# A two-phase kernel on one core: the preparation of the redone steps moved to the seam of the phases, another filling of the pipeline, 11 warm-up rounds, and the end's work dealt out anew

## Chip, cores and metric

One NeuronCore of a Trainium2 chip. The metric is the device time of one execution in microseconds, as the median of the runs. The kernel is compared with a changed version of itself.

## What is computed

Input x is (4, 128, 128, 128): 4 images, 128 channels, 16,384 positions each, all fp32. The first layer works on each position alone (its transposed twin gives the same, so out2 = out1), the second is a recurrence along the positions.

```python
t = ln(x)                                     # over the 128 channels; twice in a row
att = (sigmoid(y1) * y1) @ W_out.T            # y1 = ln(t)
t = t + att
wht = ln(t) @ W_whiten.T                      # the affine part of ln0, ln1, ln2 is kept
k = relu(wht @ W_key.T) ** 2                  # 512 hidden
t = t + sigmoid(wht @ W_recep.T) * (k @ W_value.T)
x = x + 2 * t                                 # x' below
# second layer: 4 rows (images) of 16384 positions
Wx = ln(x') @ W.T                             # then normalised over all positions: mean, var
def step(yt, wx_t):
    yt = sigmoid(wx_t + yt @ V.T)             # one position after the other
    return yt, yt
out = x' + ys
```

## The kernel before

**Layout.** The 65,536 columns are cut into L = 64 steps of NC = 1,024 columns: column c of step s is position c * 64 + s of its row, so a step holds 4 groups (G, one per image) of CH = 256 columns. Two tiles of N = 512 columns make a step (TPS = 2), 128 tiles in all (NT).

**Phase 1** computes x' and w_x = W' x' tile by tile. Every engine runs its own `step(base, m)`: m counts the steps of a software pipeline 11 deep, and inside, n0 = m, n1 = m - 1, ... are the tiles that this step works on, each with its semaphore waits. `phase1` writes 15 steps out, loops over unrolled fours, and writes the rest out. One tile's way at the start: VectorE takes the statistics of the loaded tile (LN "0", L556, L562); GpSimd adds epsilon (L934) and raises to the power -1/2 (L938) for LN "0" of tile n0 and LN "1" of the tile before it in one operation of 2 x 4 columns; VectorE makes the shift (L618), ScalarE normalises to xn (L838), GpSimd multiplies by g0 and adds b0, which gives t0 (L949, L952), VectorE takes the statistics of t0 (LN "1"). So the power of tile n0 waits for the statistics of t0 of tile n0 - 1. ScalarE then makes u (L845), TensorE turns it (L394), and so on through the hidden layer (L399 to L401, three fp32r products for one) to x' and w_x, which SP stores in HBM. The reciprocal deviations that scale w_x go through GpSimd's rs_b (L965), a transposition on VectorE (L599) and the rows `rs_rows` in HBM. Before the phase, VectorE waits for `ln0_rows` and scales g0 (L693), and makes products' weights inside its steps 1 and 2 (`prepare_products`, `prepare_halves`); GpSimd waits for the scaled g0 and TensorE for all prepared weights ahead of their first step.

**Seam.** The last two tiles take their scale from a diagonal (`late_diag`, L699) that TensorE spreads over the partitions (L492). Then the moments of w_x give bn_scale and bn_bias (L713 to L721).

**Phase 2** is the recurrence with all 16,384 / 64 = 256 stretches of an image side by side: first WARM = 12 rounds over the last steps of each stretch give a start state (`warm_y`), then 64 steps. In a round, for each of 4 groups, TensorE makes V y (L496), VectorE adds scale * w_x in PSUM (`argument`, L726), ScalarE takes the sigmoid (`state`, L885). At the end the last state must equal the one that the warm-up gave, within TOL = 2^-21, in every element; VectorE computes a flag, and if it is 0, every engine computes the 16,384 steps one after another instead. GpSimd adds each state to x' (L983), two halves a step, and SP stores it (L359) and loads what comes SLOTS = 18 steps later; the last 12 steps' w_x have a buffer of their own (`tail`).

**Redone steps.** For the 17 steps in REDO (19, 21, ..., 51) w_x is not loaded: TensorE spreads the step's row of reciprocal deviations over the partitions (`spread`, L509, four products with a one-hot column `row_pick`), VectorE multiplies x' by it (`scaled`, L741), TensorE applies W' scaled by bn_scale (L526) beside V y (L527), and ScalarE reads PSUM directly (L896). The rows are loaded by SP at the end of phase 1 (L346), cut to fp32r parts by VectorE after step 1 (L756) and 2 (L760); the scaled weights are made after steps 2 to 8 (L515, L764, L765, L518).

**End.** GpSimd's sums run to step 63. VectorE makes the difference of the last states (L776), its square, the comparison, the minimum (L782), TensorE turns that, VectorE writes the flag (L786).

## Time and profile before

| | us |
|---|---|
| median of 3 runs | 1541.49 |
| the runs | 1541.41, 1541.49, 1543.02 |
| the profiled execution: its time | 1542.79 |
| its span (first to last instruction) | 1541.0 |
| TensorE busy | 1481.9 (96%) |
| VectorE busy | 1360.2 (88%) |
| ScalarE busy | 1339.1 (87%) |
| GpSimd busy | 1132.6 (73%) |

All times in a view count from the start of the span. PE is TensorE, PEld its weight loads, DVE VectorE, ACT ScalarE, POOL GpSimd, SP SyncE, and a q behind the name is the engine's sequencer. L949 is line 949 of the kernel before; "arena<-arena,ln_rows" names what an instruction writes and reads. In square brackets stands the idle time of the engine before it and what ended it. A row of a timeline may merge several instructions (x4); the time in it then runs from the first start to the last end.

### The profile page before, as it was taken

What the parts mean: (1) busy time and instruction counts of PE and PEld (TensorE: products, weight loads), DVE (VectorE), ACT (ScalarE), POOL (GpSimd) and SP (SyncE); (2) the same over time, 40 slices, a digit from 0 to 9 for tenths busy, and PEclk for the clock granted to TensorE, in tenths of its full rate; (3) what the DMA queues carried; (4) which work ended last, traced back from release to release, by engine and by line L of the source; (5) the groups of instructions that cost most, each with busy time, mean ns of one, the idle gap of its engine ahead of it and who ended that gap; (6) DMA issues with size and microseconds to landing.
All of it is one profiled execution on the core that took longest, in us unless ns stands there. A gap on an engine that the chain in (4) does not pass through costs nothing.

```text
span 1541.0 us, 33330 instructions
## 1 busy us (share of the span) xinstructions
PE 1481.9 (96%) x6592; PEld 1026.0 (67%) x6592; DVE 1360.2 (88%) x5724; ACT 1339.1 (87%) x2742; POOL 1132.6 (73%) x1055
## 2 busy tenths in 40 slices
PE   4999999999999999999999999999999999889995
PEld 2666666666666666666666666666666666467783
DVE  4799999999999999999999999999999986796549
ACT  3899999999999999999999999999999987576555
POOL 5777777777777777777777777777777773269888
PEclk9999999999999999999999999999999999999998
DMA  2345455554555555554555555666665553699997
GB/s 95 126 142 160 159 157 164 164 163 151 156 156 156 161 164 164 158 152 159 154 156 163 164 163 177 206 209 212 212 200 191 183 178 125 236 337 418 418 405 290
DMA packets 126949, 296.73 MB, mean 193 GB/s; under 512 B 21620, under 2 KB 21748, under 8 KB 126904
## 3 DMA queue, kind: packets, MB, share of 16 engines
q1 hardware_dynamic: 126184, 295.39, 58.1%
q10 hardware_dynamic: 720, 0.86, 0.2%
q8 instruction: 14, 0.23, 0.1%
q14 instruction: 31, 0.25, 0.1%
HBM read 194.98 MB, written 101.20 MB: 192 GB/s over the span
## 4 chain that ended last, share of the span: by engine, by line
PE 92%; DVE 2%; ACT 2%; issue 1%; POOL 1%; DMA 0%; SPq 0%; DVEq 0%; POOLq 0%; ACTq 0%
PE bank L415 28%; PE bank L394 11%; PE bank L399 10%; PE bank L401 10%; PE bank L400 10%; PE bank L406 7%; PE bank L465 7%; PE bank L496 6%; PE bank L526 2%; PE bank L527 2%; ACT tail L885 1%; PE bank L509 1%; DVE ln_rows L776 1%; POOL rs_a L938 0%; DMA arena<-rs_rows 0%
## 5 line engine op out<-in xcount | busy, mean ns | idle before, releaser
L415 PE MATMUL bank<-arena,value_T 128*128 128x512 f32 x1024 | 481.4, 592 | 0.4 <-DVE arena L687 0.4
L949 POOL TENSOR_TENSOR arena<-arena,ln_rows 128x512 f32<-128x512 f32 x128 | 165.0, 1289 | 240.4 <-ACT arena L838 240.4
L556 DVE BATCH_NORM_STATS2 st<-arena 128x6 f32<-128x128 f32 x1536 | 317.1, 273 | 8.3 <-POOL arena L952 8.3
L399 PE MATMUL bank<-y_hi,key_lo 128*128 128x512 f32 x512 | 324.0, 633 | 0.0
L415 PEld LDWEIGHTS bank<-arena,value_T 128*128 128x128 f32 x1024 | 183.9, 190 | 133.9 <-issue 122.6
L394 PE MATMUL bank<-ident,arena 128*128 128x128 f32 x1536 | 233.7, 275 | 13.7 <-ACT arena L845 12.0
L838 ACT ACTIVATE arena<-arena,shift,rs_a 128x128 f32<-128x128 f32 x512 | 209.8, 482 | 21.1 <-DVE shift L618 18.9
L394 PEld LDWEIGHTS bank<-ident,arena 128*128 128x128 f32 x1536 | 188.3, 143 | 51.5 <-ACT arena L845 15.5
L938 POOL TENSOR_TENSOR rs_a<-veps_a,neg_half 128x8 f32<-128x8 f32 x129 | 211.4, 1639 | 14.5 <-POOL veps_a L934 6.6
L965 POOL TENSOR_TENSOR rs_b<-veps_b,neg_half 128x8 f32<-128x8 f32 x130 | 214.2, 1647 | 10.3 <-POOL veps_b L957 0.2
L845 ACT ACTIVATE arena<-arena,shift,rs_a 128x128 f32<-128x128 f32 x512 | 210.0, 483 | 4.4 <-DVE shift L632 4.4
L401 PE MATMUL bank<-y_hi,key_hi 128*128 128x512 f32 x512 | 201.9, 394 | 0.0
L400 PE MATMUL bank<-y_lo,key_hi 128*128 128x512 f32 x512 | 201.6, 394 | 0.0
L952 POOL TENSOR_TENSOR arena<-arena,ln_rows 128x512 f32<-128x512 f32 x128 | 165.0, 1289 | 10.1
L945 POOL TENSOR_TENSOR arena<-arena 128x512 f32<-128x512 f32 x128 | 164.1, 1282 | 7.0 <-PE bank L465 4.8
L556 DVE BATCH_NORM_STATS2 ste<-bank 128x6 f32<-128x128 f32 x512 | 114.1, 285 | 42.6 <-PE bank L394 39.3
L406 PEld LDWEIGHTS bank<-small_T,arena 128*128 128x128 f32 x1024 | 136.2, 194 | 15.0 <-ACT arena L866 4.3
L829 ACT ACTIVATE y_hi<-arena 128x512 fp32r<-128x512 f32 x128 | 80.8, 631 | 74.5 <-issue 52.2
L406 PE MATMUL bank<-small_T,arena 128*128 128x128 f32 x1024 | 138.0, 279 | 2.7 <-ACT arena L866 2.6
L400 PEld LDWEIGHTS bank<-y_lo,key_hi 128*128 128x128 f32 x512 | 98.2, 192 | 60.8 <-issue 60.3
L399 PEld LDWEIGHTS bank<-y_hi,key_lo 128*128 128x128 f32 x512 | 97.7, 191 | 60.9 <-issue 60.4
L465 PE MATMUL bank<-arena,wf_T 128*128 128x512 f32 x254 | 130.1, 593 | 1.2 <-DVE arena L611 1.2
(155 smaller groups left out, 3061.9 us busy)
## 6 DMA issues: line engine op xcount, KB each, us to landing
arena<-rs_rows SPq DMA_DIRECT2D x130, 512.0 KB, 4.9
arena<-in_x_t SPq DMA_DIRECT2D x128, 256.0 KB, 4.7
arena<-in_x_c SPq DMA_DIRECT2D x128, 256.0 KB, 5.2
x_prime<-arena SPq DMA_DIRECT2D x128, 256.0 KB, 2.1
w_x<-arena SPq DMA_DIRECT2D x128, 256.0 KB, 4.9
ahead<-x_prime SPq DMA_DIRECT2D x40, 512.0 KB, 6.3
out<-ahead SPq DMA_DIRECT2D x40, 512.0 KB, 7.2
arena<-x_prime SPq DMA_DIRECT2D x24, 512.0 KB, 8.6
```

Of the source, the lines that this page charges most:

```text
L394: mm = pe.transpose(bank[:, j * C:(j + 1) * C], tile[:, j * C:(j + 1) * C], ident[:, :])
L399: pe.matmul(bank, lo, m_hi, start=True, stop=False)
L400: pe.matmul(bank, hi, m_lo, start=False, stop=False)
L401: return pe.matmul(bank, hi, m_hi, start=False, stop=True)
L406: mm = pe.matmul(bank[:, j * C:(j + 1) * C], tile[:, j * C:(j + 1) * C], weights, start=True, stop=True)
L415: return pe.matmul(p_kv[:, :], value_T[:, j * C:(j + 1) * C], hid[j], start=(j == 0), stop=(j == HB - 1))
L465: pe.matmul(p_wx[:, :], wf_T[:, :], xp[n6 % 2], start=True, stop=True).then_inc(wx_mm, 1)
L556: s_ = dve.bn_stats(st[k][:, 6 * j:6 * j + 6], tile[:, j * C:(j + 1) * C])
L838: s_ = act.activation(xn[:, j * C:(j + 1) * C], x_tok[n0 % 2][:, j * C:(j + 1) * C], ACT.Identity, bias=shift0[:, j:j + 1], scale=rs_a[n0 ...
L845: s_ = act.activation(u[:, j * C:(j + 1) * C], t0[n1 % 2][:, j * C:(j + 1) * C], ACT.Identity, bias=shift1[:, j:j + 1], scale=rs_a[(n1 + P ...
L938: pool.tensor_tensor(rs_a[n0 % 2][:, :], veps_a[:, :], neg_half[:, :], ALU.pow).then_inc(rs_a_ok, 1)
L965: pool.tensor_tensor(rs_b[:, 0:2 * BLK], veps_b[:, :], neg_half[:, :], ALU.pow).then_inc(rs_b_ok, 1)
```

## The change

- The power of the first 8 tiles (FILL) is taken in two operations of 4 columns, LN "0" as soon as its own statistics are there (`rs_0_ok`), LN "1" after it. VectorE scales g0 inside its step 0 (`prepare_rows`); GpSimd and TensorE wait for what VectorE prepares just ahead of the first use.
- The rows of the redone steps: GpSimd clears their place in step NT, SP loads them in step NT + 4, ScalarE cuts them after phase 1, GpSimd subtracts. `row_pick` is made at the start.
- W' for them is turned at the end of phase 1, copied by ScalarE, scaled by GpSimd, turned back after step 1, copied by VectorE after step 4. VectorE also makes `less` = -identity there.
- `spread` makes two products of 512 columns instead of four of 256.
- WARM is 11; the buffer `tail` keeps 12 steps (TAIL), and REDO is the same.
- The end: TensorE makes the differences (identity times the last state, plus `less` times warm_y) and the last step's sum in PSUM; ScalarE squares the first and copies the second out; VectorE makes the sum of step 62 and compares each group; GpSimd stops after step 61. SP stores step 62, then 63, then 61, and waits for a store only where it loads into the place.

```diff
-    WARM = 12
+    WARM, TAIL = 11, 12
...
-    REDO = list(range(SLOTS + 1, L - WARM, 2))
+    REDO = list(range(SLOTS + 1, L - TAIL, 2))
     LN_EPS = 1e-5
+    FILL = 8
...
+        def filling(base, n):
+
+            return isinstance(base, int) and 0 <= base + n < FILL
...
-        wf, diag, wfs_T = (value_T[:, k * C:(k + 1) * C] for k in range(3))
+        wf, wfs_T, less = (value_T[:, k * C:(k + 1) * C] for k in range(3))
...
+            def load_rows():
+
+                sp.wait_ge(rows_zero, 1)
+                raw = rs_rows.rearrange("(n k c) -> n k c", k=2, c=N)
+                for t in range(TPS):
+                    first = TPS * REDO[0] + t + PAIR_B
+                    rows = raw[first:first + 2 * TPS * (len(REDO) - 1) + 1:2 * TPS, 1, :]
+                    for at in (0, SQ):
+                        sp.dma_start(rse_rows[t][at:at + len(REDO), :], rows).then_inc(rse_raw, 16)
...
+                if m == NT + 4:
+                    load_rows()
                 n = m - 10 - 3
-                if n % TPS == TPS - 1 and L - WARM <= n // TPS < L:
+                if n % TPS == TPS - 1 and L - TAIL <= n // TPS < L:
...
-            sp.wait_ge(rse_split, 1)
-            raw = rs_rows.rearrange("(n k c) -> n k c", k=2, c=N)[2 * REDO[0] + PAIR_B:2 * (REDO[-1] + 1) + PAIR_B, 1, :]
...
-            for s in range(L):
-                sp.wait_ge(added, TPS * (s + 1))
+            for s in list(range(L - 3)) + [L - 2, L - 1, L - 3]:
+                if s == L - 1:
+                    sp.wait_ge(end_act, G + TPS)
+                elif s == L - 2:
+                    sp.wait_ge(added_dve, TPS)
+                else:
+                    sp.wait_ge(added, TPS * (s + 1))
                 sp.dma_start(columns(out, s), xp_step(s)).then_inc(out_done[s % 4], 16)
-                if s + SLOTS < L - WARM and s + SLOTS not in REDO:
+                if s + SLOTS < L - TAIL and s + SLOTS not in REDO:
                     for g in range(G):
...
                 e = s - 2
-                if e >= 0:
+                if e >= 0 and e + SLOTS < L:
                     sp.wait_ge(out_done[e % 4], 16 * (e // 4 + 1))
-                if e >= 0 and e + SLOTS < L:
...
+                if is_tile(base, n3, 0):
+                    pe.wait_ge(dve_prep, 13)
...
-            pe.wait_ge(dve_prep, 13)
...
+            pe.wait_ge(relu_ok[1], NT)
+            pe.transpose(banks[4][:, 0:C], wf_T[:, :], ident[:, :]).then_inc(wf_turned, 1)
...
-                for g in range(G):
-                    at = g * CH % N
-                    mm = pe.matmul(rse_spread(i, g), row_pick[:, i:i + 1].to_broadcast([RP, C]), rse_parts[g * CH // N][:, at:at + CH],
-                                   start=True, stop=True)
+                for t in range(TPS):
+                    mm = pe.matmul(banks[4 + 2 * (i % 2) + t][:, :], row_pick[:, i:i + 1].to_broadcast([RP, C]),
+                                   rse_parts[t], start=True, stop=True)
...
                 if s == 2:
-                    pe.transpose(banks[6][:, 0:C], wf_T[:, :], ident[:, :]).then_inc(wf_turned, 1)
-                if s == 6:
-                    pe.wait_ge(diag_ok, 2)
-                    pe.matmul(banks[7][:, 0:C], wf[:, :], diag[:, :], start=True, stop=True).then_inc(wfs_mm, 1)
+                    pe.wait_ge(wf_scaled, 1)
+                    pe.transpose(banks[7][:, 0:C], wf[:, :], ident[:, :]).then_inc(wfs_mm, 1)
...
-                        pe.wait_ge(rse_split, 2)
-                        pe.wait_ge(rse_cut, 2 * TPS)
+                        pe.wait_ge(picked, 1)
+                        pe.wait_ge(rse_split, TPS)
                     spread(REDO.index(s + 4))
+
+            pe.wait_ge(wfs_ok, 2)
+            pe.wait_ge(redo_ok, G * len(REDO))
+            for g in range(G):
+                pe.wait_ge(y_ok[g], WARM + L)
+                pe.matmul(banks[4 + g][:, 0:CH], ident[:, :], group(wx_step(L - 1), g), start=True, stop=False)
+                pe.matmul(banks[4 + g][:, 0:CH], less[:, :], warm_y[g], start=False, stop=True).then_inc(end_mm, 1)
+            pe.wait_ge(xp_in[(L - 1) % SLOTS], 16 * ((L - 1) // SLOTS + 1))
+            for t in range(TPS):
+                pe.matmul(banks[t][:, :], ident[:, :], xp_step(L - 1)[:, t * N:(t + 1) * N], start=True, stop=False)
+                pe.matmul(banks[t][:, :], ident[:, :], wx_step(L - 1)[:, t * N:(t + 1) * N], start=False, stop=True).then_inc(end_mm, 1)
...
+            def prepare_rows():
+                dve.wait_ge(rows_ready, 16)
+                dve.tensor_scalar(g0_row, g0_row, KAPPA, None, ALU.mult).then_inc(dve_prep, 1)
...
-                    wait(dve, rs_a_ok, base + n1 + 1)
+                    if filling(base, n1):
+                        wait(dve, rs_0_ok, base + n1 + 1)
+                    else:
+                        wait(dve, rs_a_ok, base + n1 + 1)
...
+                if is_tile(base, n0, 0):
+                    prepare_rows()
...
-                if s == 1:
-                    dve.wait_ge(rse_raw, 16 * 2 * TPS)
-                    for t in range(TPS):
-                        dve.tensor_copy(rse_parts[t], rse_rows[t]).then_inc(rse_cut, 1)
-                if s == 2:
-                    for t in range(TPS):
-                        dve.wait_ge(rse_cut, t + 1)
-                        dve.tensor_tensor(rse_parts[t][SQ:RP, :], rse_rows[t][SQ:RP, :], rse_parts[t][SQ:RP, :].bitcast(f32),
-                                          ALU.subtract).then_inc(rse_cut, 1)
-                if s == 3:
-                    dve.wait_ge(wf_turned, 1)
-                    dve.tensor_copy(wf[:, :], banks[6][:, 0:C]).then_inc(diag_ok, 1)
-                    dve.tensor_scalar(diag[:, :], ident[:, :], bn_scale[:, 0:1], None, ALU.mult).then_inc(diag_ok, 1)
-                if s == 8:
+                if s == 4:
                     dve.wait_ge(wfs_mm, 1)
                     dve.tensor_copy(wfs_T[:, :], banks[7][:, 0:C]).then_inc(wfs_ok, 1)
+                    dve.tensor_scalar(less[:, :], ident[:, :], -1.0, None, ALU.mult).then_inc(wfs_ok, 1)
                 if s + 2 in REDO:
...
+            dve.wait_ge(xp_in[(L - 2) % SLOTS], 16 * ((L - 2) // SLOTS + 1))
+            for t in range(TPS):
+                for g in range(t * G // TPS, (t + 1) * G // TPS):
+                    dve.wait_ge(y_ok[g], WARM + L - 1)
+                half = xp_step(L - 2)[:, t * N:(t + 1) * N]
+                dve.tensor_tensor(half, half, wx_step(L - 2)[:, t * N:(t + 1) * N], ALU.add).then_inc(added_dve, 1)
             for g in range(G):
-                dve.wait_ge(y_ok[g], WARM + L)
-            for g in range(G):
-                dve.tensor_tensor(group(diff, g), group(wx_step(L - 1), g), warm_y[g], ALU.subtract).then_inc(compared, 1)
+                dve.wait_ge(end_act, g + 1)
+                dve.tensor_scalar(group(diff, g), banks[4 + g][:, 0:CH], TOL * TOL, None, ALU.is_le).then_inc(compared, 1)
             dve.wait_ge(compared, G)
-            dve.tensor_tensor(diff[:, :], diff[:, :], diff[:, :], ALU.mult).then_inc(compared, 1)
-            dve.wait_ge(compared, G + 1)
-            dve.tensor_scalar(diff[:, :], diff[:, :], TOL * TOL, None, ALU.is_le).then_inc(compared, 1)
-            dve.wait_ge(compared, G + 2)
             dve.tensor_reduce(agree_all[:, :], diff[:, :], AX.X, ALU.min).then_inc(agreed, 1)
...
+            act.wait_ge(rse_raw, 16 * 2 * TPS)
+            act.wait_ge(hid_mm[3], NT)
+            for t in range(TPS):
+                act.activation(rse_parts[t], rse_rows[t], ACT.Copy).then_inc(rse_cut, 1)
...
+            act.wait_ge(wf_turned, 1)
+            act.wait_ge(kv_mm, NT)
+            act.activation(wf[:, :], banks[4][:, 0:C], ACT.Copy).then_inc(wf_ok, 1)
...
+            for g in range(G):
+                act.wait_ge(end_mm, g + 1)
+                act.activation(banks[4 + g][:, 0:CH], banks[4 + g][:, 0:CH], ACT.Square).then_inc(end_act, 1)
+            for t in range(TPS):
+                act.wait_ge(end_mm, G + t + 1)
+                act.activation(xp_step(L - 1)[:, t * N:(t + 1) * N], banks[t][:, :], ACT.Copy).then_inc(end_act, 1)
...
-                if live(base, n0, PAIR_A):
+                if filling(base, n0):
+                    wait(pool, aggr_ok["0"], base + n0 + 1)
+                    wait(pool, rs_a_ok, base + n0)
+                    pool.tensor_tensor(veps_a[:, 0:BLK], variances(mv_a)[:, 0:BLK], eps_a[:, 0:BLK], ALU.add).then_inc(var_0, 1)
+                    wait(pool, var_0, base + n0 + 1)
+                    wait(pool, xn_ok, base + n0 - 1)
+                    wait(pool, u_ok, base + n0 - 1 - PAIR_A)
+                    pool.tensor_tensor(rs_a[n0 % 2][:, 0:BLK], veps_a[:, 0:BLK], neg_half[:, 0:BLK], ALU.pow).then_inc(rs_0_ok, 1)
+                    wait(pool, aggr_ok["1"], base + n0 - PAIR_A + 1)
+                    pool.tensor_tensor(veps_a[:, BLK:2 * BLK], variances(mv_a)[:, BLK:2 * BLK], eps_a[:, BLK:2 * BLK], ALU.add).then_inc(var_a, 1)
+                    wait(pool, var_a, base + n0 + 1)
+                    pool.tensor_tensor(rs_a[n0 % 2][:, BLK:2 * BLK], veps_a[:, BLK:2 * BLK], neg_half[:, BLK:2 * BLK], ALU.pow).then_inc(rs_a_ok, 1)
+                elif live(base, n0, PAIR_A):
...
+                if is_tile(base, n0, 0):
+                    pool.wait_ge(dve_prep, 2)
...
+                if is_tile(base, n0, NT):
+                    pool.memset(ln0_rows[:, :], 0.0).then_inc(rows_zero, 1)
 
             pool.wait_ge(pool_prep, 14)
-            pool.wait_ge(dve_prep, 2)
+            pool.tensor_tensor(row_pick[:, :], ident[0:RP, 0:len(REDO)], ident[0:RP, SQ:RP], ALU.add).then_inc(picked, 1)
...
-            pool.memset(ln0_rows[:, :], 0.0).then_inc(rse_split, 1)
+            pool.wait_ge(rs_b_ok, NT + PAIR_B)
+            for t in range(TPS):
+                pool.wait_ge(rse_cut, t + 1)
+                wait(pool, rse_split, t)
+                pool.tensor_tensor(rse_parts[t][SQ:RP, :], rse_rows[t][SQ:RP, :], rse_parts[t][SQ:RP, :].bitcast(f32),
+                                   ALU.subtract).then_inc(rse_split, 1)
+            pool.wait_ge(rse_split, TPS)
             pool.wait_ge(bn_dve, 6)
             pool.tensor_tensor(bn_small[:, 1:2], bn_small[:, 0:1], neg_half[:, 0:1], ALU.pow).then_inc(bn_pool, 1)
-
-            pool.tensor_tensor(row_pick[:, :], ident[0:RP, 0:len(REDO)], ident[0:RP, SQ:RP], ALU.add).then_inc(rse_split, 1)
-
-            for s in range(L):
+            pool.wait_ge(bn_ready, 1)
+            pool.wait_ge(wf_ok, 1)
+            pool.tensor_tensor(wf[:, :], wf[:, :], bn_scale[:, 0:1].to_broadcast([C, C]), ALU.mult).then_inc(wf_scaled, 1)
+
+            for s in range(L - 2):
                 pool.wait_ge(xp_in[s % SLOTS], 16 * (s // SLOTS + 1))
```

## Rows read from the trace of the kernel before

**Rows 1.** The page, part 4: the chain that ended last, by line

```profile
PE bank L415 28%; PE bank L394 11%; PE bank L399 10%; PE bank L401 10%; PE bank L400 10%; PE bank L406 7%; PE bank L465 7%; PE bank L496 6%; PE bank L526 2%; PE bank L527 2%; ACT tail L885 1%; PE bank L509 1%; DVE ln_rows L776 1%; POOL rs_a
```

**Rows 2.** Busy time by stretch: us, then each engine's busy us (instructions), TensorE's clock, DMA's share, GB/s

```profile
52.00:62.00 10.00, 8.91 (x42) 6.02 (x41) 7.12 (x32) 10.00 (x22) 6.64 (x7) 1.00 0.29 107
102.00:202.00 100.00, 100.00 (x454) 68.47 (x453) 93.99 (x422) 94.04 (x193) 75.24 (x70) 1.00 0.51 158
1395.00:1503.50 108.50, 108.22 (x492) 86.63 (x491) 55.30 (x145) 64.43 (x144) 96.06 (x79) 1.00 1.02 414
```

**Rows 3.** Timeline of the first 30 us: start us, us, engine, line, operation

```profile
0.75 0.39 SPq L293 DMA_DIRECT2D arena<-in_x_t  x1
...
6.01 0.43 DVE L693 TENSOR_SCALAR ln_rows<-ln_rows 128x512 f32<-128x512 f32 x1 [3.69 <-DMA ln_rows<-in_ln_rows]
...
8.21 1.67 POOL L938 TENSOR_TENSOR rs_a<-veps_a,neg_half 128x8 f32<-128x8 f32 x1
...
13.17 1.27 POOL L952 TENSOR_TENSOR arena<-arena,ln_rows 128x512 f32<-128x512 f32 x1
...
16.30 1.66 POOL L938 TENSOR_TENSOR rs_a<-veps_a,neg_half 128x8 f32<-128x8 f32 x1
```

**Rows 4.** SP's loads of in_x_t (L293) up to 6 us: the first and the second

```profile
DMA to landing us min/median/max: 3.3/4.3/5.3
```

**Rows 5.** Timeline from 28 to 75 us

```profile
41.16 1.64 POOL L938 TENSOR_TENSOR rs_a<-veps_a,neg_half 128x8 f32<-128x8 f32 x1
...
44.38 0.76 PE L399 MATMUL bank<-y_hi,rec_lo 128*128 128x512 f32 x1 [1.52 <-DVE y_lo L628]
```

**Rows 6.** GpSimd's groups by shape, 1240 to 1345 us: mean ns behind the busy us

```profile
L938 POOL TENSOR_TENSOR rs_a<-veps_a,neg_half 128x8 f32<-128x8 f32 x4 | 6.6, 1638 | 0.3
...
L962 POOL TENSOR_TENSOR rs_b<-veps_b,neg_half 128x4 f32<-128x4 f32 x2 | 2.0, 1018 | 0.2
```

**Rows 7.** VectorE's timeline at the seam, 1326 to 1336 us

```profile
1327.56 2.38 DVE L699 TENSOR_SCALAR arena<-ident,rs_b 128x128 f32<-128x128 f32 x8
```

**Rows 8.** Timeline from 1358 us, and ScalarE's from 1374.5 us

```profile
1360.38 1.70 ACT L885 ACTIVATE ahead<-bank,bn_bias 128x256 f32<-128x256 f32 x4 [0.15 <-DVE bank L726]
...
1366.95 1.74 DVE L760 TENSOR_TENSOR y_lo<-ln_rows,y_lo 17x512 fp32r<-17x512 f32 x1
...
1370.62 1.00 DVE L765 TENSOR_SCALAR value_T<-ident,bn_scale 128x128 f32<-128x128 f32 x1
...
1376.46 1.70 ACT L885 ACTIVATE ahead<-bank,bn_bias 128x256 f32<-128x256 f32 x4 [0.24 <-DVE bank L726]
```

**Rows 9.** Chain of work in order of time, from 1130 and from 1200 us

```profile
1130.24 0.23 PE bank L400
...
1131.82 1.72 PE bank L415 x4
...
1375.40 18.44 PE bank L496 x80
...
1404.83 0.66 PE bank L509 x4
...
1410.99 0.66 PE bank L509 x4
```

**Rows 10.** Timelines of ScalarE, GpSimd and VectorE at the end

```profile
1503.63 21.45 ACT L885 ACTIVATE tail<-bank,bn_bias 128x256 f32<-128x256 f32 x48 [0.48 <-DVE bank L726]
...
1509.62 24.56 POOL L983 TENSOR_TENSOR ahead<-ahead,tail 128x512 f32<-128x512 f32 x20
...
1525.21 10.25 DVE L776 TENSOR_TENSOR ln_rows<-tail,zero_warm 128x256 f32<-128x256 f32 x4 [0.64 <-ACT tail L885]
...
1537.49 1.22 DVE L782 TENSOR_REDUCE agree_all<-ln_rows 128x1 f32<-128x1024 f32 x1
...
1539.48 0.14 DVE L786 CAST agree_i<-agree_f 1x1 int32<-1x1 f32 x1
```

**Rows 11.** The output stores (L359) from 1525 us

```profile
DMA to landing us min/median/max: 2.6/2.6/2.6
```

33 lines of the change are left out of this document (16 added, 17 removed).

## The prediction

> **What bounds the kernel now.** I read the chain of work that ended last first, since it says which engine sets the end: TensorE for almost all of it, with short pieces of VectorE, ScalarE and GpSimd [rows 1]. The busy time by stretch cuts this up [rows 2]: in the steady part of the first phase TensorE is busy 100 of 100 us, so nothing done on another engine there counts. What can be won lies at the edges: the filling of the pipeline, the seam between the phases (the drain), the rounds of the recurrence, and the last 16 us. Each has a limit of its own, so I read each in the timeline of its engines.
>
> The filling is one chain. Tile 0's power ends at 9.88, its second sum (t0) at 14.44: 4.56 us for shift, normalisation and two GpSimd operations. The next power, behind the statistics of that t0, runs from 16.30 to 17.96 [rows 3]. That is 8.1 us a tile, and 8.3 a tile from the second power to that of tile 4 at 41.16, where the first hidden products on TensorE start at 44.38 [rows 5]. From 52 us on ScalarE is busy 10 of 10 us, then TensorE [rows 2].
>
> The recurrence goes in rounds of four groups. A plain round takes 18.44 / 10 = 1.84 us in the chain [rows 9], 1.79 at the end (21.45 / 12) [rows 10]. Between the states of steps 1 and 6 pass 16.08 us instead of 9.3: 6.8 us are lost there [rows 8]. A pair of a redone and a plain step takes 6.16 us, all of it TensorE [rows 9].
>
> At the end the last state is there at 1525.08, but VectorE's first difference, with both inputs in SBUF, took until GpSimd's last sum at 1534.18; four take 10.25 us. The flag is written at 1539.62 [rows 10] and the span ends at 1541.0, 1.4 us later. I call 1525.08 the point C; the span now ends at C + 15.9.
>
> **The change part by part.**
>
> *Filling.* Tile 0's statistics stood behind the scaling of g0, which waits for the row load until 6.01. Now they wait for their own tile alone: issued at 0.75, landed 3.3 us later [rows 3, 4], at 4.05. Statistics to power takes 1.86 as from 14.44 to 16.30. The power itself is on 4 columns: 1.02 us instead of 1.64 [rows 6]. So it ends at 4.05 + 1.86 + 1.02 = 6.9, t0 at 11.5: 2.9 us earlier. The scaling of g0 then lies under that power. For the next tiles the normaliser doesn't wait for the statistics of t0 any more: after t0 GpSimd needs 0.28 + 1.02 before the 4.56, a period of 5.9 instead of 8.1. But VectorE prepares the weights in these two steps, and the second half waits for TensorE's products, which hardly move. I take 1.0 of the possible 2.2 for tile 1 and nothing for tile 2 (bounds 0 and 3). From tile 3 on GpSimd also has rs_b's power between: 0.28 + 1.65 + 0.28 + 1.02 + 4.56 = 7.8 against 8.3, half a us for each of two tiles. The price of the split is a second power of 1.02 and an addition of 0.28, which lie under ScalarE's normalisation; if that cover were gone they'd cost 0.65 a tile. After tile 4 ScalarE and TensorE are full and nothing more is gained. Sum 2.9 + 1.0 + 1.0 = 4.9, which all of the first phase passes on, since TensorE has no idle time to absorb it. Bounds 3.5 to 6.5. The first waits of TensorE and GpSimd that move later, and row_pick at the start (GpSimd idles until 8 there), are worth 0.
>
> *Drain.* The four row loads take SP some 1.5 us of issuing after step NT+4; behind them stand one tail load and the store of one w_x tile, and behind those SP waits for the next transposed rows, so 0. The memset goes into a gap of GpSimd, ScalarE's two copies and TensorE's transposition into theirs, and GpSimd's scaling of wf lies under the first rounds. What can cost is GpSimd's two splits, 1.2 us each like its sums [rows 10], which now start when the last rs_b is done. The same power releases the second half of VectorE's L699 group, SBUF to SBUF, eight in 2.38 us [rows 7], that the last tile waits for. If VectorE is first, nothing is lost; if GpSimd is first, one or two splits are waited for, 1.3 to 2.1 (the second partly runs beside what is left of the group). VectorE has no wait on top of the power's, GpSimd has; I take 0, bounds 0 and +2.1.
>
> *One warm-up round less:* 1.85 us.
>
> *Steps 1 to 5.* The casts, the subtractions (L760, 1.74 for 17 partitions) and a copy leave VectorE's queue. What stays is a copy from PSUM and one tensor_scalar on ident (`less`), now after step 4. Its like, L765, took 1.00 [rows 8], of which some 0.7 was waiting for GpSimd, as the L699 group of the same form takes 0.3 for one [rows 7]. But GpSimd's sums now run without pause from step 0 at 2.46 a step (20 in 24.56 us [rows 10]) against rounds of 1.85, so at step 4 it has 2 or 3 halves queued. At the end, with a queue like that, the difference was not let in between two sums, but waited for all of them [rows 10]. Lower bound: it gets in at the next boundary, 1.0 + 0.2 + the shift of the round, 1.4 in all. Upper bound: it waits for the sums of steps 3 and 4, 4.7. I take 3.0, since L765 itself met no such queue and the difference did. So 6.8 - 3.0 = 3.8 gained, bounds 2.1 and 5.4.
>
> At this place the trace and a rule part. The trace has one operation that waited through eight sums of GpSimd [rows 10]. The Trainium skill (SBUF — State Buffer, Who interferes with whom) says that whoever issues first has the shared ports "for the whole instruction", which would let VectorE in after one; the sum would then be 1.6 us better.
>
> *Spreads.* Two matmuls of 512 columns for four of 256. The four take 0.66, a 512-column one of the same type 0.23 [rows 9]. By that rate the four are 0.46 of columns, and 0.2 lies at the switches to and from them, once per spread either way: 2 x 0.23 + 0.2 = 0.66. I take 0 for 17 of them. If the count of instructions set the price, 0.2 each would be won, 3.4 in all.
>
> *End.* GpSimd now stops after step 61: 1534.18 - 2 x 2.46 = 1529.27, C + 4.2. TensorE's difference of a group is two fp32 products of 256 columns, at half of 1.72 / 4 each per pass [rows 9]: 0.86 a group, from C - 1.3 (first group's state) to C + 2.2; ScalarE's squares end at C + 2.8. The last sum is two products of 512 columns a half, 1.72: C + 3.9 and C + 5.7. ScalarE copies a half in 0.6 (estimate from 0.45 for 256): C + 6.4. SP then issues step 63 and, 0.4 later, step 61. One transfer lands 2.6 after issue [rows 11]; a second one close behind adds 1.25: C + 10.3. VectorE meanwhile: two sums from C + 4.2 (it waits like the difference) to C + 5.4, four comparisons from PSUM at 0.35 to C + 6.8, the reduction 1.2, and 0.9 from there to the flag [rows 10]: C + 9.0. So the transfers are what is late next, and the span ends 1.4 after them, C + 11.7 instead of C + 15.9: 4.2 gained, bounds 2.5 and 5.4 (flag as limit).
>
> DMA moves 414 GB/s at full share while the steps are redone [rows 2], paced by GpSimd's sums. These run on earlier now, and TensorE waited for no load in the pairs (it is busy 108.2 of 108.5 us), so I count no wait for it; were there one, it would stand before VectorE's products in the pairs.
>
> **Sum.** 4.9 + 0 + 1.85 + 3.8 + 0 + 4.2 = 14.8 us. The profiled execution took 1542.8 for its span of 1541.0, so its like takes 1528.0; the median of the three runs is 1.3 below it, 1541.5, so I forecast 1526.7. 0.2% (3 us) is about what a measurement of this kernel can tell from no change.
>
> **The rivals.**
> - *The lock gives way at every boundary* (also the page's rule): `less` costs 1.4. For it L765, which waited for one sum only; against it the difference at the end. 1525.1.
> - *GpSimd wins both places*: the splits go first in the drain, +1.3 to 2.1, or `less` waits through step 4, +1.7. 1528.0 to 1530.5.
> - *Spreads are priced by instruction*, -3.4: 1523.3. Against it the 0.23 of a 512-column one.
> - *The filling gains only its head* because weight preparation and ScalarE hold the later tiles: 2.9 instead of 4.9, 1528.7. For it the full ScalarE from 52 us.
> - *The other side: the check at the end fails.* One warm-up round less may leave the two last states more than 2^-21 apart in one element; from that point the program computes all 256 x 64 steps one after another, at no less than a us each (a matmul, a VectorE and a ScalarE operation in a chain): over 16,000 us, slower. Against it: a sigmoid's slope is at most 1/4 and V is orthonormal, so 11 rounds shrink an error at least by 0.25^11 = 2.4e-7, under 2^-21 = 4.8e-7, and typical slopes are smaller.
>
> **How the numbers follow.** My forecast, every term near its value (1524.5 to 1529), 0.50; lock at each boundary 0.15; GpSimd first 0.15; spreads 0.10; head only 0.07; failed check 0.03. The cases of one sign reach from 1523.3 to 1530.5; terms that miss together add some 2 us on both sides: 1521 to 1532.5. Every case but the last is faster by far more than 0.2%: faster 0.96, within 0.01, slower 0.03.
>
> **What would show it.** Tile 0's power near 5.9 and the first hidden product on TensorE near 39.5 instead of 44.4; the L699 group as long as before or 1 to 2 us longer; between the states of steps 1 and 6 some 12.3 us, with the tensor_scalar on ident 2 to 4 us long; pairs still at 6.16; after the last state 11.7 us, the last output transfer landing after the flag. I am wrong if pairs are shorter, if the first product doesn't move by 4 us or more, or if the flag ends the span.

## The result, and the profile after

| | kernel before | changed kernel |
|---|---|---|
| time, median of its runs, us | 1541.49 | 1529.68 (1528.93, 1530.35, 1532.09, 1529.01) |
| ratio to before, 95% interval | | 0.9917 (0.9900 to 0.9933) |
| profiled execution: time / span, us | 1542.79 / 1541.0 | 1528.93 / 1527.1 |

The forecast was 1526.7, range 1521 to 1532.5. The time is 0.8% shorter than before and 3.0 us longer than forecast. The two profiled executions lie 13.9 us apart, where my sum had 14.8. Behind this nearly right sum stand terms that are not right, as the profile shows stage by stage.

**Filling.** The timeline of the changed kernel's first 40 us (start us, us, engine, line, operation, idle time before it and what ended it):

```profile
3.95 0.87 DVE L585 BATCH_NORM_STATS2 st<-arena 128x6 f32<-128x128 f32 x4 [1.62 <-DMA arena<-in_x_t]
...
5.70 1.04 POOL L977 TENSOR_TENSOR rs_a<-veps_a,neg_half 128x4 f32<-128x4 f32 x1
...
11.61 1.02 POOL L977 TENSOR_TENSOR rs_a<-veps_a,neg_half 128x4 f32<-128x4 f32 x1
...
15.39 0.64 PE L503 MATMUL bank<-arena,center 128*128 128x128 f32 x2
...
19.71 1.02 POOL L977 TENSOR_TENSOR rs_a<-veps_a,neg_half 128x4 f32<-128x4 f32 x1
...
37.73 0.77 PE L417 MATMUL bank<-y_hi,rec_lo 128*128 128x512 f32 x1 [0.83 <-DVE y_lo L664]
```

Tile 0's power ends at 6.74, 3.1 us earlier than in [rows 3], and the next comes 5.9 us behind it. But tile 2's is 8.1 behind that one, and later ones 7.7. The first hidden product moved from 44.38 [rows 5] to 37.73, and the last t0 from 1270.64 to 1263.55: 7.1 us. In the unedited repetition e0 (below) it was 39.33 and 1264.58: 5.1 and 6.1 us. The difference at the first hidden product stands already in the row L503, the last of the weight products: it ends at 16.0 here, at 17.6 there (and at 18.0 in the kernel before). The stretch from the first hidden product to the last t0, which the change leaves alone, took 1224.0 to 1226.7 us in the profiles, 1226.3 before; so the 7.1 holds some scatter, and the filling is better read at the first hidden product.

**Seam.** The timeline of the changed kernel at the end of the drain:

```profile
1321.63 1.02 POOL L1016 TENSOR_TENSOR rs_b<-veps_b,neg_half 128x4 f32<-128x4 f32 x1
1321.71 3.95 DVE L735 TENSOR_SCALAR arena<-ident,rs_b 128x128 f32<-128x128 f32 x8
...
1322.73 1.25 POOL L1031 TENSOR_TENSOR y_hi<-ln_rows,y_hi 17x512 fp32r<-17x512 f32 x1
...
1324.13 1.25 POOL L1031 TENSOR_TENSOR y_lo<-ln_rows,y_lo 17x512 fp32r<-17x512 f32 x1
```

The group that took 2.38 in [rows 7] takes 3.95: GpSimd's splits went first and VectorE got in between and behind them. From the last t0 to the start of the first warm-up state pass 67.59 us, where it was 63.97: 3.6 us lost. Of these 1.2 lie ahead of the group, 1.6 in it, and 0.8 behind it, where TensorE's second pair of rows (128x512) ran at a start-to-start of 1.0 instead of 0.54 us. The busy table by stretch has the granted clock there, the third number from the right: 0.50 is 1.2 GHz, 1.00 is 2.4 GHz.

```profile
1325.00:1328.00 3.00, 2.26 (x3) 0.70 (x3) 2.10 (x5) 0.00 (x0) 0.38 (x1) 0.63 0.33 98
1328.00:1332.00 4.00, 0.12 (x1) 0.15 (x1) 2.20 (x7) 1.14 (x3) 0.95 (x2) 0.50 0.92 312
```

**Steps 1 to 6** take 10.19 us from state to state, where it was 16.08 [rows 8]: 5.9 gained. VectorE's timeline at step 4:

```profile
1362.41 1.02 DVE L794 TENSOR_SCALAR value_T<-ident 128x128 f32<-128x128 f32 x1
```

`less` waited for one boundary of GpSimd's sums, not for their queue. Step 4 to 5 takes 2.75 us, the other steps 1.86 to 1.91.

**Pairs.** The chain of work in order of time. A spread is two products now and takes what four took [rows 9]; from the state of step 6 to the last one it is 148.68 us, before 148.62.

```profile
1406.41 0.66 PE bank L529 x2
```

**End.** VectorE's and GpSimd's timelines. The last state ends at C = 1514.40, GpSimd's last sum at 1518.58, the flag (L813) at 1523.13, and the last output lands at 1525.00, C + 10.6:

```profile
1513.80 5.93 DVE L804 TENSOR_TENSOR ahead<-ahead,tail 128x512 f32<-128x512 f32 x2
...
1521.09 1.22 DVE L809 TENSOR_REDUCE agree_all<-ln_rows 128x1 f32<-128x1024 f32 x1
...
1522.99 0.14 DVE L813 CAST agree_i<-agree_f 1x1 int32<-1x1 f32 x1
```

The stores of steps 60 to 63 (L378) land at C + 5.5 (60), C + 8.0 (62), C + 9.3 (63) and C + 10.6 (61). Between the first two the queue ran dry: the store of step 62 waits for VectorE's sum and is issued at C + 5.4. The busy table by stretch (the last two numbers are DMA's share and GB/s):

```profile
1518.40:1520.40 2.00, 1.98 (x5) 0.57 (x3) 2.00 (x5) 0.60 (x1) 0.18 (x1) 1.00 0.03 12
1520.40:1524.40 4.00, 0.27 (x1) 0.08 (x1) 2.30 (x5) 0.60 (x1) 0.00 (x0) 0.92 0.97 387
```

The span ends at C + 12.7, before at C + 15.9 [rows 10]: 3.2 gained. The stage sum: 7.1 (filling) - 3.6 (seam) + 1.4 (warm-up, 22.54 for 11 rounds against 23.92 for 12) + 5.9 + 0 + 3.2 = 14.0, up to rounding the 13.9 between the two profiles.

### The profile page after: what moved, and what is told of

It reads as the page before. It is cut to its first block, busy times and chain, and to the rows that moved or that the text cites. A ratio compares the mean times of both kernels' runs of the same rounds, so it can differ in the third digit from the quotient of the medians.

```text
span 1527.1 us, 33289 instructions
## 1 busy us (share of the span) xinstructions
PE 1484.6 (97%) x6573; PEld 1023.4 (67%) x6573; DVE 1348.1 (88%) x5715; ACT 1341.1 (88%) x2747; POOL 1134.0 (74%) x1070
## 4 chain that ended last, share of the span: by engine, by line
PE 93%; DVE 3%; issue 1%; DMA 1%; POOL 1%; ACT 0%; ACTq 0%; SPq 0%; DVEq 0%; POOLq 0%
PE bank L433 28%; PE bank L412 11%; PE bank L417 10%; PE bank L419 10%; PE bank L418 10%; PE bank L424 7%; PE bank L485 7%; PE bank L517 6%; PE bank L544 2%; PE bank L545 2%; DVE bank L762 1%; PE bank L529 1%; DVE ahead L804 0%; DMA value_T<-in_value 0%; DMA arena<-rs_rows 0%
## 5 line engine op out<-in xcount | busy, mean ns | idle before, releaser
L1019 POOL TENSOR_TENSOR rs_b<-veps_b,neg_half 128x8 f32<-128x8 f32 x130 | 214.2, 1648 | 10.3 <-POOL veps_b L1011 0.2
L412 PEld LDWEIGHTS bank<-ident,arena 128*128 128x128 f32 x1536 | 188.5, 143 | 47.3 <-ACT arena L872 14.8
L990 POOL TENSOR_TENSOR rs_a<-veps_a,neg_half 128x8 f32<-128x8 f32 x121 | 198.3, 1639 | 13.8 <-POOL veps_a L986 6.6
L1006 POOL TENSOR_TENSOR arena<-arena,ln_rows 128x512 f32<-128x512 f32 x128 | 164.9, 1289 | 10.1
```

Source lines behind the costliest of these rows:

```text
L412: mm = pe.transpose(bank[:, j * C:(j + 1) * C], tile[:, j * C:(j + 1) * C], ident[:, :])
L990: pool.tensor_tensor(rs_a[n0 % 2][:, :], veps_a[:, :], neg_half[:, :], ALU.pow).then_inc(rs_a_ok, 1)
L1019: pool.tensor_tensor(rs_b[:, 0:2 * BLK], veps_b[:, :], neg_half[:, :], ALU.pow).then_inc(rs_b_ok, 1)
```

## The experiments

Each kernel is the changed one with the edit shown. Ratios are to the kernel before, run on the same chip; their intervals are about 0.0015 to either side, so that most single edits aren't told from the changed kernel by time, and stages of the profile carry the verdicts.

**e0, e1, e2: the filling.**

> The changed kernel once more, unedited, as the measure for the three others of this call. In two of five profiles of this filling TensorE's weight products ended at 17.3 to 17.7 instead of 16.0 to 16.5, at half clock, and the time from the power of tile 1 to that of tile 2 was 9.7 instead of 8.1 to 8.2 us. Theory: VectorE's second half of the preparation waits for them and stands ahead of tile 2, so the run's time follows TensorE's clock at the start, and this kernel scatters by some 1.7 to 3 us from run to run. Rival: the scatter comes from the seam.

1530.36 us, ratio 0.9921 (0.9908 to 0.9935). Here TensorE's weight products took the long form. TensorE's timeline, this kernel:

```profile
13.02 1.86 PE L500 MATMUL bank<-vecs,arena 128*128 128x1 f32 x8 [2.16 <-DVE wf_T L615]
...
15.17 2.06 PE L502 MATMUL bank<-arena,center 128*128 128x512 f32 x2
```

and the same rows of the changed kernel's first profile:

```profile
13.15 1.05 PE L500 MATMUL bank<-vecs,arena 128*128 128x1 f32 x8 [2.16 <-DVE wf_T L615]
...
14.29 1.30 PE L502 MATMUL bank<-arena,center 128*128 128x512 f32 x2
```

The granted clock was 1.00 from 8 to 14 us in both, and from 14 to 16 us 1.00 in e0 and 0.77 where the products were short. So "at half clock" in my expectation isn't what the rows show: the products are slower at no lower granted clock. Of the nine profiles with this filling (the changed kernel, e0, e3 to e6, e8 to e10) three had the short products and the first hidden product at 37.7 to 38.2, six the long ones and 39.3 to 39.7. So 1.1 to 1.9 us of the scatter from run to run start here. The seam adds its own: from the last t0 to the first warm-up state the nine profiles with unedited splits and row loads (the changed kernel, e0 to e2, e6 to e10) have 66.5 to 68.2 us.

```diff
-    FILL = 8
+    FILL = 0
```

> The changed kernel with FILL = 0: the power of tiles 0 to 7 is again one operation on 8 columns that waits for the statistics of the tile before, the row wait stays out of tile 0's way. The change moved the first hidden product by 6.65 us, from 44.38 to 37.73. By my forecast's working the head is 2.9 (power in one piece: 0.6 less) and the split gives the rest, so that here the first hidden product comes 2.5 to 3 us later than in the changed kernel and the time is 2.6 us longer. By the periods now seen (5.9 for the first tile, then 7.7, where it was 8.25) it is 0.6 + 2.3 + 3 x 0.5 = 4.4 us longer. If the row wait alone had carried the gain, it is under 1 us longer.

1534.03 us, ratio 0.9938 (0.9924 to 0.9952), the first hidden product at 42.77. This profile has the long weight products (L503 ends at 17.7), so the split powers are worth 3.4 us at the first hidden product, between the 2.5 to 3 and the 4.4 of my two workings. Against the first profile with its short ones it is 5.0. The unsplit filling couldn't have used short ones: the power at 22.81 waits for the statistics of a t0 that GpSimd finishes at 20.92, and that t0 hangs on the power before it, not on the products. GpSimd's timeline, this kernel: periods of 8.7 and 8.1 in the rows, then 8.4.

```profile
5.96 1.67 POOL L990 TENSOR_TENSOR rs_a<-veps_a,neg_half 128x8 f32<-128x8 f32 x1
...
14.69 1.65 POOL L990 TENSOR_TENSOR rs_a<-veps_a,neg_half 128x8 f32<-128x8 f32 x1
22.81 1.65 POOL L990 TENSOR_TENSOR rs_a<-veps_a,neg_half 128x8 f32<-128x8 f32 x1
```

```diff
-                if is_tile(base, n0, 0):
-                    prepare_rows()
...
+            prepare_rows()
             phase1(dve, step)
```

> The changed kernel with the scaling of g0 (and its wait for the row load) back ahead of tile 0's statistics, the split powers kept. By both theories of the head tile 0's power starts 2.5 us later, at 8.2. If that is passed on by the whole filling, the time is 2.5 us longer; if the weight preparation in VectorE's steps 1 and 2 sets the later tiles, under 1 us longer.

1530.52 us, ratio 0.9914 (0.9900 to 0.9927). Tile 0's power starts at 8.32, 2.6 us later, but the first hidden product comes at 38.57, 0.8 later than in the changed kernel's first profile, which like this one has the short weight products: the weight preparation in VectorE's steps 1 and 2 takes up the rest. So my 2.9 for the head was worth 0.8 with the split and 1.6 without (44.38 to 42.77), and the split, for which I had 2.0, is the larger part.

**e7: what holds tile 2.**

```diff
-                if first(base, n2):
+                if first(base, n3):
                     prepare_halves()
```

> The changed kernel with the second half of the weight preparation on VectorE (the one that waits for TensorE's products) one step of the pipeline later, behind the statistics of tile 2. Nobody reads its results before tile 0's first hidden product. Theory: it is what holds the power of tile 2 at 19.7 to 21.4, 8.1 to 9.7 us behind that of tile 1; then tile 2's power comes 1.5 to 3 us earlier, the first hidden product too, and the run-to-run scatter shrinks: 1.5 to 3 us shorter. Rival: ScalarE or tile 1's own chain is just behind; then under 0.5 us shorter.

1529.38 us, ratio 0.9912 (0.9898 to 0.9926). Tile 2's power starts at 19.14, not at 21.34 as in e0 with the same long products. But VectorE's 1.95 us of preparation (22.24 to 24.19) now stand ahead of tile 3, and the first hidden product comes at 38.55, 0.8 earlier than in e0. The theory holds for the place; the size is about half of the least I expected (1.5 to 3), since the work itself stays on VectorE.

**e3: the splits.**

```diff
-            for t in range(TPS):
-                pool.wait_ge(rse_cut, t + 1)
...
             pool.tensor_tensor(wf[:, :], wf[:, :], bn_scale[:, 0:1].to_broadcast([C, C]), ALU.mult).then_inc(wf_scaled, 1)
+            pool.wait_ge(wf_scaled, 1)
+            for t in range(TPS):
+                pool.wait_ge(rse_cut, t + 1)
...
```

> The changed kernel with GpSimd's two splits of the rows moved from the end of the drain to behind its scaling of wf. Theory: the splits held the shared port against VectorE's group of eight diagonal operations (3.95 us instead of 2.38), and TensorE, waiting longer, then ran its second pair of rows at half speed (0.73 us). Then the group takes 2.4 us again and the time is 1.6 to 2.3 us shorter. Price: GpSimd's sums start 2.6 us later, so at step 4 more of them are queued and `less` may wait longer, 0 to 1.2. Rival: the group was long for another reason (the wait for rs_b's second power); then nothing moves.

1529.44 us, ratio 0.9907 (0.9894 to 0.9921). VectorE's timeline, this kernel:

```profile
1323.78 1.85 DVE L735 TENSOR_SCALAR arena<-ident,rs_b 128x128 f32<-128x128 f32 x8
```

The group takes 1.85 us, 2.1 less than with the splits, and 0.5 less than before the change, where a memset of GpSimd (L971) stood beside it: the 2.38 of [rows 7] already had a wait in it. Step 4 to 5 stayed at 2.76 with the sums starting later.

Not all of the 2.1 arrives. Behind the group VectorE now waits:

```profile
1326.46 0.69 DVE L742 TENSOR_TENSOR arena<-arena,bank 128x512 f32<-128x512 f32 x1 [0.83 <-ACT arena L904]
```

ScalarE's copy had ended at 1325.9; what ends just ahead of 1326.46 is TensorE's first pair of rows, at 1326.4, which had queued behind products at a granted clock of 0.50. From the start of the group to the first warm-up state pass 7.28 us, where e0 has 8.50 and the kernel before 7.05. So the splits cost 1.2 us on the path here (1.5 by e11, which has 7.03). And from the last t0 to the first warm-up state it is still 66.86 us, only 0.4 less than in e0, because ahead of the group the load of the last transposed rows waited 5.6 us for their stores in this profile (e0 4.8).

**e4 and e5: the row loads.**

```diff
                     sp.dma_start(half_step(wx_d, base, n10), wx[n10 % 2]).then_inc(wx_stored[n10 % 2], 16)
+                if is_tile(base, m, NT + 5):
+                    load_rows()
...
-                if m == NT + 4:
-                    load_rows()
```

> The changed kernel with the four row loads issued behind the tail load and the w_x store of the same step instead of ahead of them. Theory: the 2.0 us of issuing pushed those two transfers (768 KB) onto the small stores of the next transposed rows, whose landing then took 4.0 instead of 2.9 us, and VectorE's last product waited for them 1.2 us longer. Then the time is 1.1 us shorter (0.5 to 1.3). Rival: the row loads' own transfers are what is in the way, or the wait has another cause; then within 0.3 us of the changed kernel.

1530.21 us, ratio 0.9908 (0.9893 to 0.9923). The theory fell: the last transposed rows are still loaded 50.8 us after the last t0 (before 49.1, changed kernel 50.3, e0 50.9), though the tail load and the w_x store now land as early as before the change. What does run then is in the view of the DMA queues, this kernel, 1310.2 to 1311.9 us (packets, MB, share of 16 engines):

```profile
DMA packets 22, 0.04 MB, mean 25 GB/s; under 512 B 1, under 2 KB 1, under 8 KB 22
...
q1 hardware_dynamic: 22, 0.04, 6.5%
```

Packets of the row loads fill 6.5% of 16 engines, which is about one engine (6.25%), and at that rate (22 packets in 1.7 us) the 68 rows of the four loads keep it for some 5 us. That the small pieces of the transposed rows that fall on it wait is what e5 tests. The Trainium skill (DMA: Bandwidth & Descriptors, Why a DMA increments its semaphore by 16 and not by 1) has the rule: a copy is spread over the largest number of engines up to 16 that divides its slowest dimension, which for 17 rows is 1. The trace agrees.

```diff
 (the edit of e4, and:)
-   sp.dma_start(rse_rows[t][at:at + len(REDO), :], rows)
+   sp.dma_start(rse_rows[t][at:at + 16, :], rows[0:16])
+   sp.dma_start(rse_rows[t][at + 16:at + len(REDO), :], rows[16:len(REDO)])
```

> The changed kernel with each row load of 17 rows cut into one of 16 rows and one of 1, issued behind the tail load and w_x store of their step. Moving them behind these two changed nothing by itself (the last transposed rows were still loaded 50.8 us after the last t0, 50.3 in the changed kernel, 49.1 before), and the packets of 2,048 B then ran one after another, about 6 in half a microsecond, for some 5 us. Theory: a transfer of 17 rows runs on one of the 16 DMA engines alone, and the small stores of the transposed rows that fall on that engine wait behind it. Then the rows loads land at once, the last transposed rows are loaded at +49.1 to 49.5, and the time is 1.1 to 2 us shorter. Rival: packets to and from these rows are slow however they are cut; then no change, and up to 0.5 us longer for four more issues.

1527.84 us, ratio 0.9903 (0.9888 to 0.9918); e0 on the same chip had 1530.36. SP's timeline of e0, and under it that of e5: the stores of the transposed rows, and the load that waits for them.

```profile
1310.67 1.32 SPq L308 DMA_DIRECT2D rs_rows<-rs_turn  x4
...
1315.48 0.36 SPq L314 DMA_DIRECT2D arena<-rs_rows  x1
```

```profile
1310.05 1.30 SPq L310 DMA_DIRECT2D rs_rows<-rs_turn  x4
...
1312.99 0.36 SPq L316 DMA_DIRECT2D arena<-rs_rows  x1
```

4.8 us from store to load became 2.9, as before the change (1316.87 to 1319.74). The load is issued at +49.2, as the theory had it, and the first warm-up state comes 65.8 us after the last t0 instead of 67.3.

**e6, e8, e9: when GpSimd lets VectorE in.**

```diff
-   dve.tensor_scalar(less[:, :], ident[:, :], -1.0, None, ALU.mult)
+   dve.scalar_tensor_tensor(out=less[:, :], in0=ident[:, :], scalar=-2.0, in1=ident[:, :],
+                            op0=ALU.mult, op1=ALU.add)
```

> The changed kernel with `less` made by a scalar_tensor_tensor that reads ident twice (ident x -2 + ident) instead of a tensor_scalar with one input. In the changed kernel VectorE got in at GpSimd's next boundary and step 4 cost 0.9 us; at the end a tensor_tensor with two inputs in SBUF waited through four sums. Theory A: the number of SBUF inputs decides; then the operation waits for all sums that GpSimd has queued at step 4 (2 or 3 halves, then it runs dry for a moment): step 4 to 5 takes 1.5 to 3 us longer than the changed kernel's 2.75. Theory B: what decides is whether GpSimd's next operations are ready to go without a semaphore wait in between (at the end all are); then this one costs the same 0.9, within 0.3 us.

1529.65 us, ratio 0.9917 (0.9902 to 0.9932). Step 4 to 5 took 2.83 us, with one input 2.75: the second input makes no difference of the size that theory A asks for.

```diff
 (`less` is made ahead of dve.wait_ge(bn_pool, 1), and:)
+   if s == 4:   dve.tensor_tensor(diff[:, 0:N], diff[:, 0:N], diff[:, N:2 * N], ALU.add)
+   if s == 9:   dve.tensor_tensor(diff[:, 0:256], diff[:, 0:256], diff[:, N:N + 256], ALU.add)
+   if s == 13:  dve.tensor_tensor(diff[:, 0:C], diff[:, 0:C], diff[:, N:N + C], ALU.add)
```

> A probe on the changed kernel: `less` is made during VectorE's wait for bn_small (first user then waits for it), and three sums of two SBUF tiles into scratch are added on VectorE while GpSimd runs without pause and falls further behind: 128x512 after step 4, 128x256 after step 9, 128x128 after step 13. The output stays the reference's. With one 128x128 operation (one or two inputs) VectorE got in at GpSimd's next boundary; at the end a 128x512 sum waited 5.3 us through four, and in the kernel before a 128x256 difference 9.3 us through eight. Theory A, the form or size decides: the 128x512 and 128x256 sums wait here until GpSimd's queue is empty, 3 us and more each. Theory B, the place decides (something is special at the end): each gets in at the next boundary and takes at most 1.3 + its own 0.7, 0.4 and 0.2 us.

The three sums took 1.50, 1.06 and 0.33 us, each done within 0.6 us after GpSimd's next boundary; GpSimd's own next sum was stretched from 1.27 to 1.74, 1.45 and 1.35. VectorE's timeline, this kernel:

```profile
1365.27 1.50 DVE L796 TENSOR_TENSOR ln_rows<-ln_rows 128x512 f32<-128x512 f32 x1
```

Theory A is out: the same form and size gets in at the boundary here and waits through four at the end. (The time of its single run, 1533.06 us, has the three sums in it.)

```diff
+   dve.tensor_scalar(less[:, :], ident[:, :], -1.0, None, ALU.mult)      # now ahead of dve.wait_ge(bn_pool, 1)
-   dve.tensor_tensor(half, half, wx_step(L - 2)[...], ALU.add)
+   dve.scalar_tensor_tensor(out=half, in0=half, scalar=1.0, in1=wx_step(L - 2)[...], op0=ALU.mult, op1=ALU.add)
-   for s in list(range(L - 3)) + [L - 2, L - 1, L - 3]:
+   for s in range(L):
```

> The changed kernel with three edits at separate places. (a) `less` made during VectorE's wait for bn_small: steps 4 to 5 take 2.1 to 2.3 instead of 2.75 us (the copy of wfs_T stays), 0.5 to 0.7 gained. (b) VectorE's sum of step 62 as a scalar_tensor_tensor: if the tensor_tensor form is what waits through GpSimd's queue, the first half is done by C + 1.8 instead of C + 4.7 and the flag comes 2 us earlier; if not, it ends at C + 4.7 as before. (c) The outputs are stored in the order 61, 62, 63, where 61 waited behind 63: its store starts at C + 4.3, the last one (63) at C + 6.7 instead of 61's at C + 7.0, and lands 2.7 us later, C + 9.4 instead of C + 10.6: the span ends at C + 11.2 to 11.7 instead of C + 12.7. In all 1.5 to 2.2 us shorter than the changed kernel.

1529.37 us, ratio 0.9903 (0.9887 to 0.9920). (a) Step 4 to 5 takes 1.86: all of the 0.9 comes back, the copy of wfs_T fits beside the round. (b) The other form waited 5.33 us through all four sums as well. (c) The last output lands at C + 10.1, the span ends at C + 12.3, 0.5 earlier and not 1 to 1.5. The last five stores landed 1.27 us apart, 3.4 us after issue in the median, where one alone takes 2.6 [rows 11].

**e10: the round and the spreads.**

```diff
-    WARM, TAIL = 11, 12
+    WARM, TAIL = 12, 12
...
-                for t in range(TPS):
-                    mm = pe.matmul(banks[4 + 2 * (i % 2) + t][:, :], row_pick[:, i:i + 1].to_broadcast([RP, C]),
-                                   rse_parts[t], start=True, stop=True)
+                for g in range(G):
+                    at = g * CH % N
+                    mm = pe.matmul(rse_spread(i, g), row_pick[:, i:i + 1].to_broadcast([RP, C]), rse_parts[g * CH // N][:, at:at + CH],
+                                   start=True, stop=True)
```

> The changed kernel with two things undone that lie in different stages, for one look: twelve warm-up rounds again, and each spread as four products of 256 columns instead of two of 512. By my forecast the round adds 1.85 us between the first warm-up state and the state of step 0 (22.5 in the changed kernel), also where the first round of a run is longer, and the pairs stay at 6.16 to 6.18 us, so that step 6 to the last state still takes 148.6 us. If the count of instructions sets the price, the pairs take 0.2 us more each, 152 us in all.

1533.33 us in a single run. Twelve rounds took 24.50 us, eleven 22.06 to 23.36 in the other profiles: one is worth about 1.7 (24.50 less their mean of 22.8). Most of the scatter lies in the first three rounds; from the fifth on a round takes 1.86 in most of them. From the state of step 6 to the last one it is 149.0 us, where the kernels with two products and nothing added there have 148.6 to 148.7, so four products cost at most 0.4 us in all. The chain of this kernel has the spread of four products at the same 0.66 us as that of two:

```profile
1410.47 0.66 PE bank L530 x4
```

**e11: all together.**

```diff
 (the edits of e3, e5, e7 and e9 (a), and:)
+   if s == L - 3: pool.wait_ge(added_dve, TPS)          # GpSimd, ahead of its sums of step 61
-   for s in list(range(L - 3)) + [L - 2, L - 1, L - 3]:
+   for s in list(range(L - 3)) + [L - 2, L - 3, L - 1]:
```

> All edits that gained, in one kernel, and one new: the rows in loads of 16 and 1 behind the tail load and w_x store (1.4 to 1.8 us in e5), GpSimd's splits behind the scaling of wf (1.6 to 2.1, and up to 0.7 where TensorE's second rows ran at half clock), the second half of the weight preparation one step later (0.8 where TensorE's clock is low at the start, 0 where not), `less` during the wait for bn_small (0.9). New: GpSimd waits for VectorE's two sums of step 62 ahead of its own sums of step 61, and the outputs are stored in the order 62, 61, 63. In the queue after steps 4, 9 and 13 VectorE's sums got in at each boundary, at the end neither form did. If what it needs there is a pause of GpSimd, both sums are done by C + 3.1, GpSimd ends at C + 5.6, the flag comes some 1.5 us earlier and the last output lands near C + 9.4: the span ends at C + 11.6 to 12.2 instead of 12.7. If something else holds VectorE, nothing moves or both wait on each other's order and the end is up to 1 us longer. In all 5 to 6 us shorter than the changed kernel: a ratio to the kernel before of 0.988.

1526.14 us, ratio 0.9888 (0.9872 to 0.9904): the interval lies beyond e0's (0.9908 to 0.9935). By the ratios it is 4.5 to 5.1 us shorter than the changed kernel, where I expected 5 to 6. The seam is back to 63.94 us from the last t0 to the first warm-up state (before 63.97), steps 1 to 6 take 9.29 instead of 10.18. VectorE's and GpSimd's timelines at the end, this kernel:

```profile
1510.37 3.51 DVE L805 TENSOR_TENSOR ahead<-ahead,tail 128x512 f32<-128x512 f32 x2
...
1514.02 2.49 POOL L1050 TENSOR_TENSOR ahead<-ahead,tail 128x512 f32<-128x512 f32 x2 [1.28 <-issue]
```

VectorE's first sum was not let in at the boundary at 1511.4 either; it ran when GpSimd paused at 1512.74. The flag is written at C + 6.6 instead of C + 8.7. Yet the last output lands at C + 10.8 and the span ends at C + 12.8. The view of the output stores of this kernel from 1510 us, and its busy table:

```profile
DMA to landing us min/median/max: 3.9/5.2/6.4
```

```profile
1400.00:1500.00 100.00, 100.00 (x429) 76.08 (x428) 53.39 (x137) 62.97 (x142) 90.18 (x74) 1.00 1.02 414
```

DMA is full here until the last state and beyond. From the start of step 8 to C pass 144.9 to 145.0 us in the changed kernel, e9 and e11 alike, which is TensorE's pace; what differs is the end. In all three the store of step 63 is issued at C + 6.6, since it waits for TensorE's and ScalarE's last sum, and with 2.6 us for a store alone it can't land before C + 9.2. In e9 and e11 the queue is still behind then: their stores land 1.27 us apart up to the last (in e11 at C + 7.0, 8.3, 9.5 and 10.8), whatever the flag and the order. In the changed kernel the queue had run dry before step 62, and its last three stores landed as one alone and two close behind it.

## Why the prediction was right or wrong

- **What bounds the kernel:** right, TensorE in the first phase and in the pairs. "I count no wait for it" (for DMA at full share) held for the pairs, and in the changed kernel for the end too. It stops holding as soon as the end is shortened further: in e9 and e11 the stores queue.
- **Filling, 4.9:** measured 7.1, beyond its bound of 6.5; at the first hidden product 6.7, and 5.1 in e0. The step that failed is that the head's "2.9 us earlier" is handed on in full. It is worth 0.8 with the split (e2) and 1.6 without (e1), since VectorE's weight preparation holds the next tiles; the split, for which I had 2.0, gave 3.4 (e1). By tiles: tile 1 gained 2.2 where I took 1.0 of it; "nothing for tile 2" held in the first profile (a period of 8.1), while e0 lost 1.6 there (9.7). That the first hidden product came at the forecast 39.5 in the six profiles with long weight products (39.3 to 39.7) is luck: a head too large and a split too small. I had written that TensorE's products "hardly move". The change itself hardly moved them (18.0 before, 17.6 in e0), but they end up to 1.6 us apart between runs, and since the change they are on the path.
- **Drain, 0:** the step that failed most, by 3.6 (2.6 to 4.3 in the nine profiles with an unedited drain), beyond its bound of 2.1. I took the case "If VectorE is first, nothing is lost": GpSimd was first. The group grew by 1.6 to 2.1, of which 1.2 to 1.5 reach the first state (e3, e11), near the rival's size of 1.3 to 2.1. And of the four row loads I counted SP's issuing, not their transfers: one engine, 1.4 to 1.9 us on the small stores behind them (e5). The 0.8 behind the group came with a granted clock of 0.63; e0 had 1.00 there and lost nothing behind it (4.56 us from the group's end to the first state, before 4.67).
- **One round, 1.85:** right in mechanism: a plain round takes 1.86; 1.4 in the pair of profiles and 1.7 by e10, as the first rounds differ from run to run.
- **Steps 1 to 5, 3.8:** the rival of a lock that gives way at every boundary held, 5.9 measured, beyond my bound of 5.4. The step that failed is "it waits for the sums": I carried the one observation from the end [rows 10] to a place where L765 stood beside it. By the Trainium skill (SBUF — State Buffer, Who interferes with whom), whose rule ends the wait after one instruction, the sum was 1.6 better, close to what came. The traces agree with it after steps 4, 9 and 13 (e6, e8), and not at the end, where 5.3 us through four sums were measured (e9, and in the kernel before 9.3 through eight).
- **Spreads, 0:** right; 0.66 either way (e10), and at most 0.4 us in all 17.
- **End, 4.2:** 3.2. The order of events was as forecast, VectorE waiting to C + 4.7 and the transfers landing last, at C + 10.6 (forecast 10.3). The term that was mis-sized is the time from the last landing to the end: 2.1 us, not the 1.4 that I took from the flag of the kernel before. What a further shortening would meet, the queue of stores, wasn't in my terms (e9, e11).

The total came close by luck: a loss of 3.6 in the drain that I hadn't forecast, 1.0 too much for the end and 0.4 too much for the round met gains that I had put 2.1 too low in the steps and 2.2 too low in the filling. The 3.0 us between forecast and median are the 0.8 of the sum and the scatter: the changed kernel's profile is the shortest of its four runs, and the profile before was longer than its own median.

Left open: why VectorE gets in at GpSimd's boundaries in the middle of the recurrence and not at its end, where neither another form (e9) nor fewer sums in the queue (e11) helped, only a pause. The places differ in more than that: at the end both engines read `tail`, while in e8 VectorE read two halves of one tile and GpSimd no `tail`; no run tested that. Left open too is why the same weight products take 2.9 or 4.6 us from run to run, with no lower granted clock in the longer case.

## What to carry to other kernels

A transfer whose row count has no large divisor up to 16 runs on few DMA engines and delays small transfers behind it; cut 17 rows into 16 and 1. When work moves to a place where an engine is idle, look at what the shared port and the DMA queues do there, not only at who issues it. And before an end is shortened, see whether its last transfer is issued late, as in the changed kernel, or is only the last of a full queue, as in e9 and e11, where the last stores landed 1.27 us apart in either order.

## What the runs showed of the hardware

- Four loads of 17 rows of 2 KB kept about one of 16 DMA engines busy (6.5% share, e4; some 5 us by its rate). From the first of the 1 KB stores behind them to the load that waits for these, 4.0 to 5.6 us passed (4.8 in e0), with 16 and 1 rows 2.9 (e5).
- VectorE operations with two SBUF inputs, 128x128 to 128x512, were let in at the next boundary between GpSimd's sums and stretched GpSimd's next one by 0.1 to 0.5 us (e8); at the end of the program such operations waited through two, four and eight sums.
- A 512 KB store landed 2.6 to 2.7 us after issue into an empty queue, and 1.27 us behind the one before it in a full one (e9, e11).
- TensorE's eight one-column products took 1.05 or 1.86 us from run to run at a granted clock of 1.00.
